# A decoder layer on one core: the second half of the self attention's probabilities is weighted by VectorE instead of GpSimd

## The edit

GpSimd keeps the first four heads only. VectorE's program gets a new function, `weigh_second`, called right after the second reciprocal, ahead of the second `c_shift` (in body 0 ahead of the copy `g12`); it waits for that reciprocal and multiplies the second four heads. The transposes of that half wait for its semaphore `a_nd`.

```diff
--- before.py
+++ after.py
@@ -221,7 +221,7 @@
         su_yc = sem("su_yc")
 
         names = dict(
-            a_v=1, a_qk0=1, a_k1=1, a_qc=1, a_k0c=2, a_k1c=1, a_sc=2, a_mx=2, a_ex=8, a_rc=2, a_nr=2,
+            a_v=1, a_qk0=1, a_k1=1, a_qc=1, a_k0c=2, a_k1c=1, a_sc=2, a_mx=2, a_ex=8, a_rc=2, a_nr=1, a_nd=1,
             b_pT=2, b_pc=2, b_o=1, b_oc=1, b_y=1, b_x1=1,
             v_in=1, v_mm=3, v_c0=1, v_c1=1, v_c2=1,
             c_st=1, c_mvd=1, c_ved=1, c_rs=1, c_xnd=1, c_bo=1, c_T=1, c_xTc=1, c_sc=3, c_mx=3, c_sb=3, c_ex=3, c_sm=3, c_rc=3, c_nr=6,
@@ -732,11 +732,10 @@
                 if has(c):
                     bias(c)
                 if has(a):
-                    for g in range(2):
-                        after(pool, "a_rc", a, g + 1)
-                        h = slice(g * REP, (g + 1) * REP)
-                        nc.gpsimd.tensor_tensor(a_p[:, h, :], a_p[:, h, :], a_rec[:, h].rearrange("p (h t) -> p h t", t=1).broadcast_to([T, REP, T]),
-                                                ALU.mult).then_inc(S["a_nr"], 1)
+                    after(pool, "a_rc", a, 1)
+                    h = slice(0, REP)
+                    nc.gpsimd.tensor_tensor(a_p[:, h, :], a_p[:, h, :], a_rec[:, h].rearrange("p (h t) -> p h t", t=1).broadcast_to([T, REP, T]),
+                                            ALU.mult).then_inc(S["a_nr"], 1)
                 if isinstance(i, int) and i == 3:
                     pool.wait_ge(zeroed, 16)
                 if has(f):
@@ -986,6 +985,12 @@
                     after(dve, "a_ex", a, REP * (g + 1))
                     nc.vector.reciprocal(a_rec[:, hs], a_sum[:, hs]).then_inc(S["a_rc"], 1)
 
+                def weigh_second():
+                    after(dve, "a_rc", a)
+                    h = slice(REP, 2 * REP)
+                    nc.vector.tensor_tensor(a_p[:, h, :], a_p[:, h, :], a_rec[:, h].rearrange("p (h t) -> p h t", t=1).broadcast_to([T, REP, T]),
+                                            ALU.mult).then_inc(S["a_nd"], 1)
+
                 if has(c):
                     second_xn(c)
                 if has(e):
@@ -1009,6 +1014,7 @@
                     first_xn(6, NB)
                     g_copy("g11")
                     row_rec(1)
+                    weigh_second()
                     g_copy("g12")
                     dve.wait_ge(router_sum, 1)
                     nc.vector.scalar_tensor_tensor(out=router_c[:, :], in0=bank[6][:, 0:E], scalar=2.0 / C, in1=router_w[:, :], op0=ALU.mult, op1=ALU.add).then_inc(router_cd, 1)
@@ -1447,7 +1454,7 @@
                 if has(e):
                     route(e)
                 for g in range(2):
-                    after(pe, "a_nr", a, g + 1)
+                    after(pe, ("a_nr", "a_nd")[g], a)
                     for k in range(REP):
                         last = nc.tensor.transpose(bank[g][:, k * T:(k + 1) * T], a_p[:, g * REP + k, :], identity[:, :])
                     last.then_inc(S["b_pT"], 1)
```

## What the kernel has to compute

```python
x = x + attn(layernorm(x), ...)       # causal, 8 heads, grouped keys and values
x = x + xattn(layernorm(x), ctx, ...) # 16 heads, 77 context rows
x = x + ffn(layernorm(x), ...)        # argmax router, 8 experts, and a shared expert
# in attn:
scores = einsum('bqhrd,bkhd->bhrqk', q, k) * scale
scores = where(causal, scores, finfo.min)
probs = softmax(scores, axis=-1)      # the change concerns the product with 1 / sum
y = einsum('bhrqk,bkhd->bqhrd', probs, v)
```

## Where the time went without the edit

| | |
|---|---|
| median of 3 runs (lowest to highest) | 204.67 us (203.1 to 205.02) |
| profiled execution: its time, its span | 203.46 us, 201.6 us |
| TensorE matmuls | 183.8 us busy (91%) |
| VectorE | 127.6 us (63%) |
| ScalarE | 113.8 us (56%) |
| GpSimd | 84.1 us (42%) |
| mean granted clock of TensorE | 0.982 |
| chain that ended last, by engine | PE 68%, DVE 12%, ACT 4%, POOL 4% |

### Its profile

The page is one execution under the profiler, slowest core; times in us unless marked ns, Lnnn a source line. Parts: engine busy times, 40 slices in busy tenths (PEclk is TensorE's granted clock), DMA queues, the critical chain, the costliest instruction groups (busy, mean ns, idle before and its releaser), DMA issues.

```text
span 201.6 us, 4717 instructions
## 1 busy us (share of the span) xinstructions
PE 183.8 (91%) x1440; PEld 134.4 (67%) x1448; DVE 127.6 (63%) x445; ACT 113.8 (56%) x357; POOL 84.1 (42%) x144
## 2 busy tenths in 40 slices
PE   7899899799999999999999999998888768999970
PEld 2597785576877668778768768866667623567750
DVE  1598653943744685897896897897966860433330
ACT  1546536866865975874874874873442501655530
POOL 0214311461453346339348447447271220156672
PEclk9999999999999999999999999999999996999995
DMA  6999999960000000000000000000000014344100
GB/s 191 301 312 351 405 318 249 285 155 0 0 3 0 0 3 2 3 3 26 0 6 20 0 24 2 0 29 0 0 31 26 0 52 117 98 112 119 39 22 0
DMA packets 13891, 16.66 MB, mean 83 GB/s; under 512 B 1886, under 2 KB 12386, under 8 KB 13616
## 3 DMA queue, kind: packets, MB, share of 16 engines
q1 hardware_dynamic: 11104, 13.17, 22.6%
q10 hardware_dynamic: 1904, 1.67, 3.0%
q0 software_dynamic: 864, 1.58, 2.3%
HBM read 9.97 MB, written 6.90 MB: 84 GB/s over the span
## 4 chain that ended last, share of the span: by engine, by line
PE 68%; DVE 12%; ACT 4%; POOL 4%; issue 4%; DMA 4%; ACTq 1%; DVEq 0%; POOLq 0%
PE bank L1632 7%; PE bank L1331 6%; PE bank L1274 6%; PE bank L1294 5%; PE bank L1348 4%; DMA wqT_s<-in_wqT 4%; PE bank L1283 3%; PE bank L1452 3%; PE bank L1319 3%; PE bank L1637 3%; PE bank L1171 2%; PE bank L1267 2%; PE bank L1501 2%; PE bank L1487 2%; ACT a_p L524 2%
## 5 line engine op out<-in xcount | busy, mean ns | idle before, releaser
L738 POOL TENSOR_TENSOR a_p<-a_p,a_rec 128x512 f32<-128x512 f32 x16 | 16.6, 1040 | 33.8 <-DVE a_rec L987 33.8
L524 ACT ACTIVATE a_p<-bank,a_nmax 128x128 f32<-128x128 f32 x64 | 22.9, 387 | 1.9 <-DVE a_nmax L982 1.8
L717 POOL TENSOR_TENSOR c_main<-c_p,c_rec 128x384 f32<-128x384 f32 (+1 forms) x24 | 18.2, 760 | 11.4 <-DVE c_rec L879 8.3
L777 POOL DMA_INDIRECT out<-yg,G x15 | 14.7, 983 | 19.8 <-DVE yg L1161 19.2
L1294 PE MATMUL bank<-G,c_xnT 128*128 128x462 f32 (+2 forms) x48 | 18.6, 520 | 0.9 <-ACT G L445 0.5
L1331 PE MATMUL bank<-vo_s,c_pT 128*128 128x128 f32 x160 | 19.4, 276 | 0.0
L1155 DVE TENSOR_TENSOR hg<-th,bank 128x256 f32<-128x256 f32 x15 | 6.3, 421 | 20.1 <-ACT th L649 20.1
L1331 PEld LDWEIGHTS bank<-vo_s,c_pT 128*128 128x128 f32 x160 | 18.6, 192 | 0.2
L488 ACT ACTIVATE c_p<-c_p 128x462 f32<-128x462 f32 (+1 forms) x24 | 13.4, 559 | 9.2 <-DVE c_p L870 9.2
L501 ACT COPY vo_s<-bank 128x512 f32<-128x512 f32 (+1 forms) x24 | 12.3, 516 | 8.1 <-PE bank L1274 4.1
L1274 PE MATMUL bank<-vo_w,ctx_b 96*64 96x256 f32 x128 | 15.8, 387 | 1.0 <-DVE r_log L903 1.0
(11 more groups left out here) (191 smaller groups left out, 436.3 us busy)
## 6 DMA issues: line engine op xcount, KB each, us to landing
x_slots<-fill_row SPq DMA_DIRECT2D x1, 4754.5 KB, 31.4
ug_w<-in_ug SPq DMA_DIRECT2D x1, 2048.0 KB, 11.9
G<-x_slots SPq DMA_DIRECT2D x15, 128.5 KB, 2.1
dn_w<-in_dn SPq DMA_DIRECT2D x1, 1024.0 KB, 13.9
xwqT_s<-in_xwqT ACTq DMA_DIRECT2D x1, 512.0 KB, 3.9
wqT_s<-in_wqT ACTq DMA_DIRECT2D x1, 512.0 KB, 7.1
wo_s<-in_wo ACTq DMA_DIRECT2D x1, 512.0 KB, 10.7
xwo_s<-in_xwo SPq DMA_DIRECT2D x1, 512.0 KB, 11.7
```

The source lines that it names most:

```text
L524: nc.scalar.activation(a_p[:, h, :], bank[g][:, h % REP * T:h % REP * T + T], ACT.Exp, bias=a_nmax[:, h:h + 1], accum_out=a_sum[:, h:h + 1 ...
L717: nc.gpsimd.tensor_tensor(*weighted(h0, h1, tail), ALU.mult).then_inc(S["c_nr"], 1)
L738: nc.gpsimd.tensor_tensor(a_p[:, h, :], a_p[:, h, :], a_rec[:, h].rearrange("p (h t) -> p h t", t=1).broadcast_to([T, REP, T]), ALU.mult). ...
L777: nc.gpsimd.indirect_dma_start(out=out_rows, out_offset=bass.IndirectOffsetOnAxis(ap=ids_all[:, (s - 1) * RW + 2 * C:s * RW], axis=0), in_ ...
```

## On the chip

The kernel now needs 2.4% more time.

| | before | with the change |
|---|---|---|
| median of 4 runs each (lowest to highest) | 203.88 us (203.07 to 205.02) | 208.99 us (207.49 to 209.72) |
| ratio, 95% interval | | 1.0237 (1.0146 to 1.0328) |
| profiled execution: its time, its span | 203.46 us, 201.6 us | 209.66 us, 207.8 us |
| first row maximum of the first batch starts | 16.50 us | 18.98 us |
| from the first to the last batch's second reciprocal | 107.35 us | 110.35 us |

A forecast was written before the change was run, and what follows sets the result against it. The prediction took TensorE to bound the kernel in the steady batches. Its terms, -0.4 (second batch) + 0.3 (third and fourth) + 1.05 (looped) + 0.65 (last), gave +1.6 us: 206.2 us, range 204.2 to 208.2.

The forecast's parts named there:

- VectorE's price of the pass: In VectorE's program ahead of the cross attention's second score shift: about 0.65 us for the pass, 0.7 us with the wait.
- The gain of 0.4 us in the second batch: GpSimd's second weighting, 1.05 us on the chain of waits there, gives way to VectorE's 0.65 us pass: about -0.4 us.
- The third and fourth batches, +0.3 us: These two batches, which have more TensorE work, may lose 0.3 us together.
- The absorption of 0.35 us in each looped batch: VectorE's waits around residual sum and key copy absorb some 0.35 of 0.7 us; about 0.35 remain per batch, 1.05 in three.
- The last batch, +0.65 us: VectorE itself is on the chain right after the second reciprocal, so the pass's whole 0.65 us count.

## Looking back

### Why the prediction was wrong

The prediction was +1.6 us, 206.2 us, with a range to 208.2 us; the first median was 208.99 us. It had the direction and the main cause, a pass that VectorE takes over ahead of the second shift of the cross attention's scores, and missed the sum. What the prediction left out is how VectorE's delay reaches the other engines: ScalarE's program in the second batch and GpSimd's in the looped ones. With such a pass alone, into an unused tile while GpSimd still weighted both halves, the stretch from the first second reciprocal to the last batch's `c_xn` rose from 116.31 to 119.56 us; with the change it is 120.06 us, and with the change but no pass, the second half weighted by no engine, it is 116.25 us. So 3.25 of the 3.75 us that the batches lose are VectorE's pass where it stands; that is the main cause. The terms of the sum, one by one:

**VectorE's price of the pass: right.** About 0.65 us for the pass and 0.7 us with the wait were estimated; the pass takes 0.69 us, and in a looped batch the slots that follow it come 0.70 us later after the second reciprocal (4.06 us as against 3.36). The page "VectorE: DVE Perf Modes" of the Trainium skill, in its section on the errata of SBUF sources, gives 691 ns for a float32 `tensor_tensor` addition of 512 elements; the trace of this multiplication agrees with its 0.69 us.

**The gain of 0.4 us in the second batch: wrong, and the step that failed.** The prediction took GpSimd's half, which stood on the chain of waits there, for what held TensorE, and a half that is ready sooner for a gain. The half was indeed ready sooner. Counted from the second reciprocal, TensorE's second transposes of that batch started after 0.96 us with the change (39.29 to 40.25) and after 1.35 us before (36.82 to 38.17). But the batch became 0.75 us longer instead of 0.4 us shorter. The copies that TensorE needs next stand in ScalarE's program behind the exponential that waits for VectorE's second shift, so they came later with it. From ScalarE's timeline of that batch before the change:

```profile
38.23 0.59 ACT L488 ACTIVATE c_p<-c_p 128x462 f32<-128x462 f32 x1 [0.65 <-DVE c_p L870]
...
39.19 0.42 ACT L445 COPY G<-bank 128x308 f32<-128x308 f32 x1
```

and after it:

```profile
41.45 0.59 ACT L488 ACTIVATE c_p<-c_p 128x462 f32<-128x462 f32 x1 [1.40 <-DVE c_p L869]
41.94 0.57 ACT L568 COPY a_pT<-bank 128x512 f32<-128x512 f32 x1
42.41 0.42 ACT L445 COPY G<-bank 128x308 f32<-128x308 f32 x1
```

The exponential waited 0.65 us before and 1.40 us with the change. The first half's transposes had ended at 39.91 us, yet their copy (41.94) came behind it, and the copy of a setup product `G` came 3.12 us after the second reciprocal instead of 2.37; half of TensorE's products waited 0.96 us for `G`. With ScalarE's copies put ahead of that exponential in this one batch, it took 15.51 us instead of 16.70, as against 15.95 us before: the gain of 0.44 us was there, and the order ate it. With the half weighted by no engine, and so ready sooner still, the batch took 15.93 us: in the old order there was nothing to gain at all. The prediction followed the half to TensorE, and left out what a later VectorE does to ScalarE. This term is 1.15 us off, over half of the 2.15 us by which the sum of 1.6 us misses 3.75.

**The third and fourth batches, +0.3 us: too small.** They lost 0.28 and 0.31 us. The first is the pass; the second does not come with an extra pass alone and goes with 0.29 us in which VectorE's program stood without a releaser that the profile shows, ahead of the first shift of the next batch; its cause is open.

**The absorption of 0.35 us in each looped batch: too large.** The three passes cost 0.75, 0.49 and 0.43 us, 1.67 us in all where 1.05 had been forecast. The prediction counted slack at VectorE's key copy, 0.35 us, of which the rows it names give 0.29 (from 93.55 to 93.84 us), and let GpSimd's work "move likewise". But that work leads to the next batch's row maximum by a path of its own, with less slack: from VectorE's slots to GpSimd's scatter, its weighting of the cross attention and its factor `r_rstd` for the router's layernorm, and from there back to VectorE. From VectorE's timeline of a looped batch before the change:

```profile
99.80 0.18 DVE L987 RECIPROCAL a_rec<-a_sum 128x4 f32<-128x4 f32 x1
...
103.16 0.15 DVE L953 CAST slots_s<-slot_f 128x1 uint32<-128x1 f32 x1
...
109.76 0.47 DVE L898 TENSOR_SCALAR r_xn<-xs,r_mv,r_rstd 128x128 f32 x1 [0.44 <-POOL r_rstd L692]
110.42 0.29 DVE L862 COPY c_xnT<-bank 128x128 f32<-128x128 f32 x1 [0.18 <-PE bank L1290]
110.62 0.68 DVE L982 TENSOR_REDUCE a_nmax<-bank 128x4 f32<-128x512 f32 x1
```

and from GpSimd's:

```profile
104.16 1.07 POOL L708 DMA_INDIRECT x_slots<-rows_s,slots_s  x1 [2.93 <-DVE slots_s L953]
...
109.18 0.55 POOL L692 TENSOR_TENSOR r_rstd<-r_ve,minus_half 128x1 f32<-128x1 f32 x1
```

After the change, from VectorE's timeline of the same batch:

```profile
104.36 0.17 DVE L986 RECIPROCAL a_rec<-a_sum 128x4 f32<-128x4 f32 x1
...
108.42 0.15 DVE L952 CAST slots_s<-slot_f 128x1 uint32<-128x1 f32 x1
...
115.02 0.47 DVE L897 TENSOR_SCALAR r_xn<-xs,r_mv,r_rstd 128x128 f32 x1 [0.46 <-POOL r_rstd L692]
115.41 0.28 DVE L861 COPY c_xnT<-bank 128x128 f32<-128x128 f32 x1
115.61 0.68 DVE L981 TENSOR_REDUCE a_nmax<-bank 128x4 f32<-128x512 f32 x1
```

and from GpSimd's:

```profile
109.42 1.07 POOL L708 DMA_INDIRECT x_slots<-rows_s,slots_s  x1 [5.10 <-DVE slots_s L952]
...
114.44 0.54 POOL L692 TENSOR_TENSOR r_rstd<-r_ve,minus_half 128x1 f32<-128x1 f32 x1
```

Count from the second reciprocal (99.80 and 104.36). VectorE's slots come at 3.36 and 4.06 us, GpSimd's scatter at 4.36 and 5.06, its `r_rstd` at 9.38 and 10.08, VectorE's `r_xn` (the router's input) at 9.96 and 10.66: all 0.70 us later, since GpSimd works from the scatter to `r_rstd` without a pause and nothing on that path absorbs anything. The only slack is at the copy `c_xnT`, ahead of the row maximum in VectorE's program, which waited 0.18 us for TensorE before and follows `r_xn` directly after. The row maximum comes at 10.82 and 11.25 us, so 0.43 us remain of 0.70. In the first looped batch there was no such slack: its row maximum came 0.69 us later. The chain of waits, which in the looped batches ran on TensorE alone before, follows this path after the change: `r_rstd` at 99.13 us, `r_xn` at 99.68, `c_xnT` at 100.08, the row maximum at 100.35.

**The last batch, +0.65 us: nearly right.** VectorE is on the chain there, and the start of `c_xn` came 0.75 us later; it was 9.70 or 9.71 us behind the second reciprocal in every kernel with the pass in that body, and 8.95 or 8.96 us in every other.

**What the prediction did not have: the start.** 2.48 us of the two profiled spans' difference arose before the first changed instruction, with TensorE's first products 0.70 us later behind a load and a granted clock of 0.72 instead of 1.00 from 10 to 16 us. Over eight profiles, of this kernel and its variants, that point lay between 16.50 and 22.53 us without following the pass. The two medians differ by 5.11 us, 1.36 us more than the batches account for. The batches' 3.75 us are 1.8% of the kernel before; the measured ratios were 1.0237 and, on another chip, 1.0146 (1.0079 to 1.0212). That the rest of the first ratio is chance of the start fits both, and was not shown; had the batches' 3.75 us been all, the median would have been 207.6 us, inside the range to 208.2.

**The two engines' halves do not run side by side.** The reciprocals of the two halves come 1.39 us apart (98.41 and 99.80 us in a looped batch before the change) and GpSimd needs 1.04 us for a half. It started on the first half at 98.66 us and had ended it at 99.70 us, before the second one's reciprocal was there. So the change did not make two engines work side by side; it moved work from an engine that waited to one that others wait for.

### What to carry to other kernels

An engine's share of busy time (VectorE 63% before) does not say what a pass on it costs; ask instead what stands behind the pass in its program, which engines wait for that, and what stands behind those waits in their programs. A hand-over that comes sooner is worth nothing while the consumer comes later still; taking the work out altogether, as one run did here, shows what there is to gain in the programs' present order, and an order of the other engines' programs that lets the consumer start may give more (15.51 us against 15.93 in the second batch). When slack is counted, it has to be counted on every path that meets again at the next stage, and the least of them counts.

### What the runs showed of the hardware

When VectorE's extra pass and GpSimd's weighting of the second half ran side by side, GpSimd's took 1.54 or 1.55 us instead of 1.04 in seven of the eight batches. From the timeline of the kernel before with the extra pass, a looped batch:

```profile
87.74 0.69 DVE L993 TENSOR_TENSOR spare<-wqT_s,a_rec 128x512 f32<-128x512 f32 x1
87.79 1.54 POOL L739 TENSOR_TENSOR a_p<-a_p,a_rec 128x512 f32<-128x512 f32 x1 [0.35 <-DVE a_rec L988]
```

VectorE's pass (87.74), which started first, kept its 0.69 us; GpSimd's half (87.79) became 0.50 us longer. The page "SBUF — State Buffer" of the Trainium skill, in its section on the two separate sides, says that VectorE and GpSimd share one pair of ports, that an operation of VectorE with two SBUF inputs can take it for its whole length against a GpSimd operation that reads SBUF, and that the other engine then waits. By that rule GpSimd would end 1.04 us after VectorE's 88.43 us, at 89.47 us; it ended at 89.33 us, so the trace agrees to 0.14 us. GpSimd's first half, beside VectorE's pass over PSUM (0.64 us), keeps its 1.04 us. In the first batch GpSimd's half starts first, and the roles are exchanged. From the timeline of the same kernel:

```profile
23.88 1.04 POOL L739 TENSOR_TENSOR a_p<-a_p,a_rec 128x512 f32<-128x512 f32 x1 [1.58 <-DVE a_rec L988]
23.90 1.56 DVE L993 TENSOR_TENSOR spare<-wqT_s,a_rec 128x512 f32<-128x512 f32 x1
```

GpSimd's half (23.88) keeps its 1.04 us there, and VectorE's pass (23.90) takes 1.56 us instead of 0.69. In the kernel with the change the two engines' halves never overlap, and all eight of GpSimd's take 1.04 to 1.05 us, so this contention is no part of the measured loss.
